# Three indirect transfers with every sequence of a first pass, and one ScalarE tap moved ahead of two exponentials

## The diff under test

GpSimd issues up to three indirect transfers after the power of each sequence from 4 on; before, it was two after an even sequence and three after an odd one. A batch's transfers still begin no earlier than the sequence at which its places are known (8, 20, 36 and 52 chunks at sequences 4, 7, 11 and 15). So 35 of the 64 are issued among the powers instead of 30; sequences 4, 8, 10, 12 and 14 issue one more each, and the row after the last power has 29 instead of 34. On ScalarE, the first tap of unit 3 comes ahead of the exponentials of `tot_all` and `w_all` instead of behind them.

```diff
             for j in range(1, SEQS):
                 root_pair(j)
                 known = max([hi for lo, hi in BATCHES if j >= hi // CPS - 1 + 3], default=0)
-                for n in range(done, min(done + 2 + j % 2, known)):
+                for n in range(done, min(done + 3, known)):
                     scatter(n)
                     done = n + 1
             for n in range(done, NCH):
                 scatter(n)
...
             act.activation(t[2][:, :], bank[3][:, :], ACT.Copy).then_inc(cs_copied, 1)
+            tap_zero(0, 0, 3)
             act.activation(tot_all[:, :, :].rearrange("p c h -> p (c h)"), bank[4][:, :], ACT.Exp).then_inc(exps_done, 1)
             act.activation(w_all[:, :, :].rearrange("p c h -> p (c h)"), bank[5][:, :], ACT.Exp).then_inc(exps_done, 1)
-            for u in range(3, 5):
-                tap_zero(0, 0, u)
+            tap_zero(0, 0, 4)
             act.wait_ge(csp_ready, 1)
```

## What the kernel has to compute

```
xn  = layernorm(x)                                # first pass: moments of every token
s   = mamba2_block(xn)                            # in_proj, causal conv of 4 taps, SiLU, chunked scan, gate, RMS norm, out_proj, + xn
idx = argmax(xn @ sign(tile_sigs).T, axis=-1)     # one of 8 experts for every token
g   = silu(xn @ W[idx] + b[idx])                  # the expert's 256x256 matrix
out = x + s * g
```

## Baseline

| | |
|---|---|
| median of 3 runs | 850.69 us (848.12 to 854.17) |
| profiled execution, its own time | 850.32 us |
| its span | 848.2 us |
| TensorE busy | 725.5 us (86%) |
| VectorE busy | 671.5 us (79%) |
| ScalarE busy | 592.5 us (70%) |
| GpSimd busy | 489.9 us (58%) |
| chain that ended last, by engine | PE 50%; DVE 16%; ACT 10%; issue 9%; POOL 8%; DMA 5% |
| chain: GpSimd's indirect transfers (L446) | 5% |

### Its profile

One profiled execution on the slowest core, in us unless ns is written; L12 is line 12 of the kernel. 1 busy time (PEld: TensorE's weight loads), 2 busy tenths in 40 slices (PEclk: granted clock), 3 DMA queues, 4 the chain that ended last, 5 costly groups with the idle time before them and its releaser, 6 DMA issues.

```text
span 848.2 us, 17017 instructions
## 1 busy us (share of the span) xinstructions
PE 725.5 (86%) x5002; PEld 514.8 (61%) x5002; DVE 671.5 (79%) x1291; ACT 592.5 (70%) x1130; POOL 489.9 (58%) x615
## 2 busy tenths in 40 slices
PE   5574466599989999999999999999999999999973
PEld 3574432487956576566657666666656656665752
DVE  4999877643478989798988889798898979888871
ACT  5686633465677786968777686967778696777760
POOL 7387777665554654645565464645555464556563
PEclk9999997699999999999999999999999999999997
DMA  6876472698850142331404142240514234140410
GB/s 188 312 262 216 176 254 99 189 298 269 260 145 13 39 121 63 98 101 51 137 15 139 54 110 70 82 127 25 139 40 122 60 94 116 37 140 17 112 38 25
DMA packets 70475, 102.88 MB, mean 121 GB/s; under 512 B 11129, under 2 KB 51393, under 8 KB 70433
## 3 DMA queue, kind: packets, MB, share of 16 engines
q1 hardware_dynamic: 58801, 73.28, 29.6%
q0 software_dynamic: 10528, 28.27, 10.1%
q10 hardware_dynamic: 1104, 0.79, 0.3%
HBM read 64.94 MB, written 37.36 MB: 121 GB/s over the span
## 4 chain that ended last, share of the span: by engine, by line
PE 50%; DVE 16%; ACT 10%; issue 9%; POOL 8%; DMA 5%; SPq 1%; DVEq 0%; ACTq 0%; POOLq 0%
PE bank L1394 11%; PE bank L1260 8%; PE bank L1255 7%; DVE xc L988 6%; POOL sorted_scratch L446 5%; PE bank L1415 4%; PE bank L1408 4%; PE bank L1333 3%; DMA ffn_x<-sorted_scratch 2%; PE bank L1322 2%; PE bank L1433 2%; ACT sz L656 2%; ACT Em L704 2%; PE bankL L1322 2%; PE bank L1302 2%
## 5 line engine op out<-in xcount | busy, mean ns | idle before, releaser
L988 DVE SCALAR_TENSOR_TENSOR xc<-bank,conv_w_scaled,xc 128x511 f32<-128x511 f32 (+2 forms) x288 | 213.9, 743 | 26.5 <-ACT xc L636 22.9
L546 POOL TENSOR_TENSOR y<-y,sz 128x512 f32<-128x512 f32 x48 | 61.3, 1276 | 166.9 <-DVE y L1121 166.8
L1255 PE MATMUL bank<-xT,w_in 128*128 128x512 f16 x576 | 142.4, 384 | 5.7 <-DVE xc L988 3.2
L1394 PE MATMUL bank<-w_out,y 128*128 128x256 f32 x512 | 124.3, 386 | 7.2 <-DVE BT L1044 3.9
L708 ACT ACTIVATE xsT<-bank 128x512 f32<-128x512 f32 x64 | 38.0, 594 | 109.5 <-PE bank L1333 109.5
L1394 PEld LDWEIGHTS bank<-w_out,y 128*128 128x128 f32 x512 | 94.6, 190 | 25.0 <-issue 6.7
L1260 PE MATMUL bank<-xT,w_in 128*128 128x512 f16 x372 | 90.7, 380 | 22.2 <-DVE S L1138 21.0
L1255 PEld LDWEIGHTS bank<-xT,w_in 128*128 128x128 f16 x576 | 56.9, 104 | 59.3 <-issue 7.8
L636 ACT ACTIVATE xc<-bank,conv_bias_all,conv_w_scaled 128x512 f32<-128x512 f32 x96 | 74.2, 774 | 22.7 <-PE bank L1255 21.9
L1039 DVE SCALAR_TENSOR_TENSOR Em<-Em,bank 128x1024 f32<-128x1024 f32 x64 | 77.4, 1210 | 5.7 <-ACT Em L704 5.7
L722 ACT ACTIVATE bank<-xc,D_by_channel 128x128 f32<-128x128 f32 x256 | 79.2, 366 | 0.0
(11 more groups left out here) (234 smaller groups left out, 1668.3 us busy)
## 6 DMA issues: line engine op xcount, KB each, us to landing
ea_by_channel<-ea_scratch SPq DMA_DIRECT2D x30, 512.0 KB, 8.0
ffn_x<-sorted_scratch SPq DMA_DIRECT2D x72, 128.0 KB, 3.7
gate_scratch<-ffn_gate POOLq DMA_DIRECT2D x72, 128.0 KB, 4.0
xT_scratch<-xTs SPq DMA_DIRECT2D x16, 512.0 KB, 3.5
xT<-xT_scratch SPq DMA_DIRECT2D x16, 512.0 KB, 9.9
out<-ob SPq DMA_DIRECT2D x16, 512.0 KB, 10.6
xg<-in_L_attn_x SPq DMA_DIRECT2D x15, 512.0 KB, 5.1
xin<-in_L_attn_x SPq DMA_DIRECT2D x15, 512.0 KB, 3.5
```

Source lines behind the costliest of these rows:

```text
L988: nc.vector.scalar_tensor_tensor(xc[:, b, u, tap:], bank[u % 2][:, 0:SEQ - tap], cws[:, u, TAPS - 1 - tap:TAPS - tap], xc[:, b, u, tap:], ...
L1255: last = mm(bank[u % 2][:, :], wz[:, w, k, DI + u * P:DI + (u + 1) * P], xT[:, b, a, k, :], start=(i == 0), stop=(i == 3 * KT - 1))
L1394: last = mm(bank[3][:, 2 * P:], y[:, c, k, :], wo[:, k, :], start=(k == 0), stop=(k == ZT - 1))
```

## A guess before measuring

The prediction took the expert stage's start to bound the kernel: its first transpose, waiting for GpSimd's transfers, would come 2.7 us earlier, limited by the taps. So 850.7 - 2.7 gave 848.0 us, range 844.0 to 851.5.

## Timing with the edit

The kernel needs nearly the same time, 0.42% less.

The change makes the kernel 0.42% faster: 847.17 us (median of 16 runs, 844.33 to 853.33) against 851.01 us (median of 16 runs, 848.12 to 854.17), a ratio of 0.9958 with a 95% interval of 0.9942 to 0.9974. Of 851 us that ratio is 3.6 us, with an interval of 2.2 to 4.9; the two medians lie 3.8 us apart.

A forecast was written before the change was run, and what follows sets the result against it.

The forecast's parts named there:

- Two paths end at the same place, the transfers' one last: Expert stage's start: first transpose at 157.06 us waits for the transfers' load; VectorE's taps, also needed, end at 154.07.
- Five fewer transfers end the row up to 6.6 us earlier: GpSimd's row of indirect transfers: at about 1.33 us each, five fewer end transfers and load up to 6.6 us earlier.
- The moved tap is worth 1.6 us: ScalarE, unit 3: matmuls end at 141.44, the tap started at 143.06, so the taps can end 1.6 us earlier.
- The added transfers delay the first pass by 1.9 us: First pass on GpSimd: five transfers added among the powers move all that follows about 1.9 us later.
- The first term: Power at 44.35 us follows a transfer without a gap, in the chain; one more transfer costs about 1.3 us.
- The 0.6 us: At 90.84 us GpSimd had 0.67 us to spare, so one more transfer costs about 0.6 us.
- The other three: Remaining added transfers in the first pass: expected to fit into waits; the opposing case had them cost 1.3 us each.
- The first transpose near 154.4 us: Expert stage's start: taps end near 154.4 us and the first transpose runs near 154.4 instead of 157.06.
- The expert stage and the main loop keep their pace, so the gain stays: After the first transpose: both later stages run as before, so the 2.7 us gain remains in the total.

## Review

### Why the prediction was right, and which of its steps was not

Both kernels were profiled twice, in two pairs, and four variants once each: the tap moved alone, the transfers moved alone, the whole change with two transfers at sequence 4, and the whole change with the loads held back. Where no pair is named, the numbers are those of the first.

The main cause of the gain is that the load of the first sorted tiles no longer comes last at the start of the expert stage. Five indirect transfers fewer stand in GpSimd's row after the first pass, the last one is issued at 147.05 us instead of 151.38, the loads go out at 149.98 instead of 154.31, and TensorE's first transpose, which had waited for a load until 157.06 us, runs at 154.19, right behind the last tap of sequence 0. With both parts of the change in place but the loads held back until that tap, the first transpose fell back to 156.92 us and the ratio to before was 0.9997 (0.9976 to 1.0018), clear of the change's 0.9942 to 0.9974: without the early loads no gain was left to see.

Point by point:

- *Two paths end at the same place, the transfers' one last.* Right. With the tap moved alone, VectorE's taps ended 1.2 us earlier in the trace and the time did not move (0.9998, 0.9978 to 1.0019), because the transpose still waited for the load. With the transfers moved alone, the load was early and the transpose waited for the taps until 156.05 us; the ratio was 0.998 (0.9957 to 1.0002), which leaves open how much of the gain this part makes by itself. The traces show that each part frees one of two paths and that the later one releases the transpose.
- *Five fewer transfers end the row up to 6.6 us earlier.* As a bound this held. Each came at 1.31 us, not 1.33 (32 after the last power, from 106.52 to 147.05 us), and GpSimd entered the row 2.2 us later (0.84 of it by the execution's own start, 1.36 by the change), so the last one was issued 4.3 us earlier. This was more than the taps' path left to be earned, so the size did not matter.
- *The moved tap is worth 1.6 us.* Right in the first pair of profiles: from the start of the copy ahead of it on ScalarE to the tap it is 2.88 us without the move and 1.30 us with it, a difference of 1.58 us. Over eight profiles, from that copy to the last tap instruction on VectorE, it was worth 1.2 to 1.7 us (13.9 to 14.0 us without the move, 12.3 to 12.7 us with it). A table load of 1.28 us and two exponentials had stood in between. The Trainium skill, "ScalarE: Activation LUTs", section "What ACT_TABLE_LOAD costs", gives about 1283 ns for the load and about 1380 ns more for a drain; the trace agrees on the load with 1.28 us but shows no drain of that length around it, and the trace decides here: the copy ended at 140.78, the load ran from 140.79 and the exponential started at 142.09.
- *The added transfers delay the first pass by 1.9 us, 1.3 of it at sequence 4, 0.6 at sequence 12, and the other three fit into waits.* The sum was mis-sized, it measured 1.36 us. The first term is right: with two transfers instead of three at sequence 4 and all else of the change, only 0.2 us of the delay was left. The 0.6 us was the wrong term: sequence 13's power came 5.46 us after sequence 12's instead of 5.34, 0.1 us more. The other three came out at next to nothing, as forecast, but not by waits alone. With more transfers out by sequence 10, the one behind sequence 11's power is the first of a batch whose places were not yet worked out, and GpSimd waited 1.35 us for VectorE's work on them. Sequence 12's power then came 7.32 us after sequence 11's instead of 6.63. Other intervals were shorter, as from sequence 13's power to sequence 14's with 5.45 us instead of 5.97, and from sequence 5's to sequence 15's it was 58.22 us against 58.11.
- *The first transpose near 154.4 us.* It stood at 154.19, but by errors that nearly cancel, which is luck: sequence 1's power came 0.84 us later in this execution; the first pass was delayed by 0.5 us less than forecast; and the three matmuls of the cumulative sums ended 0.7 us earlier, counted from sequence 15's power, because TensorE's clock rose from 1.2 to 2.4 GHz (0.5 to 1.00 granted) during the third of them, which took 1.02 us, against 1.80 before. In a second profile of the same kernel the clock rose later, the third took 1.92 us, and the first transpose ran at 155.87.
- *The expert stage and the main loop keep their pace, so the gain stays.* For the main loop this is the step that failed. From its first gather to the last addition of the output it took 592.3 to 592.8 us in the three profiles with the old counts of transfers and 593.5 to 596.4 us in the five with the new ones. In both pairs of profiles each sequence from the second on kept its 37.6 us up to the last one, and there the changed kernel gave back 1.7 us in the first pair and 1.6 in the second, to a fall of TensorE's clock that the last section shows. In the first pair the first gather was issued 5.1 us earlier (241.18 against 246.31) and the last addition only 3.9 us earlier. The expert stage took 78.1 to 80.0 us with the old counts of transfers and 76.7 to 78.9 us with the new ones; the ranges overlap, and whether the change shortens it is not settled.

The sum forecast 2.7 us and the measured gain is 3.6 us, with 2.7 inside its interval of 2.2 to 4.9. That the start of the expert stage is what moved is shown; that the size agrees is in part luck, because the two pairs of profiles do not add up to it. The first transpose came 2.9 us earlier in the first pair and 1.7 us earlier in the second. From there to the main loop's first gather the changed kernel was 2.3 us faster in the first pair and 0.7 us slower in the second, and in the main loop it lost 1.20 and 2.75 us. So its last addition came 3.9 us earlier in one pair and 1.8 us later in the other. If the main loop loses as much in every execution, the earlier first transpose does not pay for the whole gain. Where the rest comes from is not settled: no part was isolated whose time is known that finely, and two executions of one kernel differ by more.

### What to carry to other kernels

When a chain shows an engine's long row of work just ahead of a stage, look for what else the stage's first instruction waits for, and when that ends: the slack of this second path, here 157.06 against 154.24 us, is all that shortening the row alone can earn, and a part that moves the second path alone earns nothing. Work moved from the row into an earlier pass costs only where the engine comes late there: the same transfer cost 1.3 us at sequence 4, where the engine had no wait to fill, and about 0.1 us at sequence 12. Moving work ahead can also make it meet an input that is not ready yet, as the 1.35 us of waiting behind sequence 11 shows. For a gain of half a per cent, one profile of each kernel is good for reading who waits for whom, but its end-to-end difference is not good for the size.

### What the runs showed of the hardware that was not expected

TensorE's granted clock fell in sequence 15 in all five profiles of kernels with the transfers moved, and in none of the three with the transfers in place. The step there took 11.1 to 12.4 us against 9.5 us. The windows of the kernel before (stretch, us, busy time and count of PE, PEld, DVE, ACT, POOL, then granted clock, DMA share, GB/s):

```profile
808.00:811.00 3.00, 1.05 (x5) 0.91 (x6) 1.88 (x3) 3.00 (x8) 2.61 (x4) 1.00 0.01 1
811.00:814.00 3.00, 3.00 (x31) 2.73 (x29) 1.74 (x3) 0.15 (x1) 0.28 (x1) 1.00 0.00 0
```

and of the kernel after:

```profile
803.00:806.00 3.00, 1.24 (x6) 1.07 (x7) 2.07 (x3) 2.96 (x8) 2.59 (x4) 1.00 0.00 0
806.00:809.00 3.00, 3.00 (x12) 2.62 (x11) 0.88 (x2) 0.00 (x0) 0.09 (x1) 0.53 0.00 0
```

In both, TensorE is busy for less than half of the first stretch (1.05 and 1.24 of 3 us), by the same waits (1.77 us for ScalarE and 1.07 us for VectorE), and then fully; before, the clock stays at 2.4 GHz (1.00), after, it is down to about 1.2 GHz (0.53) for the next 3 us, and 12 matmuls are done in them instead of 31. The Trainium skill, "TensorE: Matmul & The Clock Gate", section "What's actually happening", has it that the throttled clock is the default state and that activity releases it. The trace after agrees: the fall follows a stretch of little work, and under full work the clock is back to 0.90 in the 3 us behind it. The trace before shows that the same lull need not cost the clock (1.00 throughout). Why the same lull led to a fall in one kernel and not in the other was not tried; that it goes with the transfers' place is a pattern of eight profiles, not a cause that was shown. In two of the five, the transfers moved alone and the whole change with two transfers at sequence 4, the clock also fell at the main loop's start (granted 0.59 from 255 to 258 us and 0.50 from 249 to 252 us, where the kernel before has 1.00), and the fourth addition to the output came 48.5 us after the first gather instead of 46.8.
